# Low f16 parts of the second batch and the halves of the negated maxima made on POOL

### Which function is being tuned?

```python
# x: (2, 128, 16, 16). x = x + conv-like scan of a group norm; tokens t: (2, 256, 128)
qkv = einsum('bsh,oh->bso', layernorm(t), w_qkv)          # q, k, v: 8 heads of 16
attn = einsum('bhqd,bhkd->bhqk', q, k) / sqrt(16)
attn = softmax(attn + bias)                               # bias: pos*log(0.9) for pos <= 0, else 0
t = t + einsum('bso,co->bsc', attn @ v, w_out) + b_out
t = t + ffn(layernorm(t))                                 # table-like: bits of 16-channel windows
```

### Which lines change?

Three things. ACT copies q and k of tiles 2 and 3 from PSUM to SBUF as f32 (`qk32`) ahead of their high parts, and POOL subtracts the high parts from that copy, in place of DVE from PSUM; `v_part(2)` and `v_part(3)` no longer wait for low parts. The halves of the negated maxima of all four groups are made on POOL, in three instructions (one of them a scaled f32 copy, `shift32`) where DVE had two. In POOL's list the low parts stand ahead of `t1b`, the halves of groups 0 and 1 behind `t1b`, those of groups 2 and 3 behind `on` of groups 0 and 1.

```diff
@@ POOL
+            for t in range(HALVES, NT):
+                pool.wait_ge(s_qk32, t - HALVES + 1)
+                for o, parts in enumerate((q_parts[:, t, :, 1, :, :], k_parts[:, t, :, :, 1, :])):
+                    pool.wait_ge(s_hi, 2 * t + 1 + o)
+                    pool.tensor_tensor(parts, twice(qk32[:, t - HALVES, P * o:P * (o + 1)]),
+                                       (q_parts[:, t, :, 0, :, :], k_parts[:, t, :, :, 0, :])[o],
+                                       ALU.subtract).then_inc(s_lo1, 1)
+
             pool.wait_ge(s_bc, 48)
             for b in range(B):
                 pool.wait_ge(s_t1, b + 1)
                 for t in tiles(b):
                     pool.tensor_tensor(t1b[:, t, :], t1[:, t, :], bout_bc[:], ALU.add).then_inc(s_t1b, 1)
 
+            def shift_parts(g):
+                pool.wait_ge(s_max, HG * (g + 1))
+                link(pool.tensor_scalar(mparts[:, g, :, :, 0], negmax[:, g, :, :], 1 / SHIFT_UNIT, 0.0,
+                                        ALU.mult, ALU.add),
+                     pool.tensor_scalar(shift32[:, g, :, :], negmax[:, g, :, :], 1 / SHIFT_UNIT, 0.0,
+                                        ALU.mult, ALU.add))
+                pool.tensor_tensor(mparts[:, g, :, :, 1], shift32[:, g, :, :], mparts[:, g, :, :, 0],
+                                   ALU.subtract).then_inc(s_mp, 1)
+
+            shift_parts(0)
+            shift_parts(1)
             for g in range(NG - 1):
                 pool.wait_ge(s_rsum, g + 1)
                 pool.tensor_tensor(on[:, g, :, :], ...).then_inc(s_on, 1)
+                if g + 2 < NG:
+                    shift_parts(g + 2)
@@ ACT
             def high_parts(t):
                 act.wait_ge(s_qkv, t + 1)
+                if t >= HALVES:
+                    act.copy(qk32[:, t - HALVES, :], qkv_ps[:, t, 0:2 * P]).then_inc(s_qk32, 1)
                 act.copy(q_parts[:, t, :, 0, :, :], twice(qkv_ps[:, t, 0:P])).then_inc(s_hi, 1)
                 act.copy(k_parts[:, t, :, :, 0, :], twice(qkv_ps[:, t, P:2 * P])).then_inc(s_hi, 1)
 
             def v_part(t):
-                act.wait_ge(s_lo, 2 * t + 2)
+                if t < HALVES:
+                    act.wait_ge(s_lo, 2 * t + 2)
@@ DVE
                 dve.tensor_reduce(negmax[:, g, :, quadrant], ..., AX_X, ALU.max, negate=True).then_inc(s_max, 1)
-                if h % HG == HG - 1:
-                    dve.wait_ge(s_max, h + 1)
-                    if g == 0:
-                        dve.wait_ge(s_pad, 8)
-                    parts = [mparts[:, g, :, :, i] for i in range(2)]
-                    link(dve.tensor_scalar(parts[0], negmax[:, g, :, :], 1 / SHIFT_UNIT, None, ALU.mult))
-                    dve.scalar_tensor_tensor(parts[1], negmax[:, g, :, :], 1 / SHIFT_UNIT, parts[0],
-                                             ALU.mult, ALU.subtract).then_inc(s_mp, 1)
...
             largest(2)
-            low_parts(2)
             largest(3)
-            low_parts(3)
             largest(4)
@@ PE
             def transpose_stacks(g):
-                pe.wait_ge(s_lo, 2 * HALVES * (b + 1))
+                pe.wait_ge((s_lo, s_lo1)[b], 2 * HALVES)
@@ PE, scores_by_key, pairs c = 0 and 1
-                        pe.wait_ge(s_lo, 2 * HALVES * (c + 1))
+                        pe.wait_ge(s_lo, 2 * HALVES)
```

More of the change, by code:

```diff
@@ L102, in conv_attn_ffn @@
         q_parts = sb("q_parts", [P, NT, HEADS, 2, 2, HD], F16)
+        qk32 = sb("qk32", [P, HALVES, 2 * P])
         k_parts = sb("k_parts", [P, NT, HEADS, 2, 2, HD], F16)
@@ L109, in conv_attn_ffn @@
         negmax = sb("negmax", [P, NG, HALVES, HG])
+        shift32 = sb("shift32", [P, NG, HALVES, HG])
         mparts = sb("mparts", [P, NG, HALVES, HG, VW], F16)
@@ L176, in conv_attn_ffn @@
         s_hi, s_v, s_lo = sem("hi_ready"), sem("v_ready"), sem("lo_ready")
+        s_qk32, s_lo1 = sem("qk32_ready"), sem("lo_ready_second_batch")
         s_stacks, s_even, s_odd = sem("stacks_done"), sem("even_stacks"), sem("odd_stacks")
```

### Where does the old version spend its time?

One profiled execution on the slowest core, in us unless ns is written; L12 is line 12 of the kernel. 1 busy time (PEld: TensorE's weight loads), 2 busy tenths in 40 slices (PEclk: granted clock), 3 DMA queues, 4 the chain that ended last, 5 costly groups with the idle time before them and its releaser, 6 DMA issues.

```text
span 59.7 us, 938 instructions
## 1 busy us (share of the span) xinstructions
PE 38.6 (65%) x283; PEld 23.7 (40%) x283; DVE 43.9 (73%) x154; ACT 27.0 (45%) x59; POOL 23.4 (39%) x41
## 2 busy tenths in 40 slices
PE   0004679979969259926895897999597986900130
PEld 0004338625223147404681493597563445300100
DVE  1044772369969747999979999988789998699710
ACT  4300247963256377842999339348594000210010
POOL 4789006999999988910000003040000900060000
PEclk9999999999999999999999999999999999999555
DMA  0660100000000000000000000000000000010002
GB/s 0 165 186 8 44 0 0 0 0 0 0 0 5 0 0 0 0 5 0 0 0 11 0 0 0 0 0 0 0 0 0 11 0 0 0 67 21 0 0 88
DMA packets 1564, 0.91 MB, mean 15 GB/s; under 512 B 404, under 2 KB 1560, under 8 KB 1560
## 3 DMA queue, kind: packets, MB, share of 16 engines
q1 hardware_dynamic: 1104, 0.79, 4.3%
q10 hardware_dynamic: 456, 0.08, 0.6%
HBM read 0.60 MB, written 0.26 MB: 14 GB/s over the span
## 4 chain that ended last, share of the span: by engine, by line
DVE 43%; PE 29%; ACT 14%; issue 5%; DMA 5%; DVEq 0%
DVE negmax L623 5%; DMA x_sb<-in_x_dram 5%; PE ps L855 4%; PE ps L836 4%; PE ps L710 4%; ACT probs L392 3%; PE ps L805 3%; PE ps L871 3%; PE ps L838 3%; DVE q_parts L524 2%; DVE stacks L532 2%; DVE k_parts L526 2%; DVE xt L510 2%; DVE cand L583 2%; DVE xf L576 2%
## 5 line engine op out<-in xcount | busy, mean ns | idle before, releaser
L623 DVE TENSOR_REDUCE negmax<-ps 128x2 f32<-128x512 f32 x16 | 10.7, 675 | 1.2 <-PE ps L805 1.1
L392 ACT ACTIVATE probs<-ps 128x1024 f32<-128x1024 f32 x8 | 8.0, 1022 | 3.6 <-PE ps L838 3.5
L278 POOL TENSOR_TENSOR on<-pvq,rsum 128x256 f32<-128x256 f32 x3 | 1.9, 636 | 19.3 <-DVE rsum L547 19.3
L836 PE MATMUL ps<-stacks 128*128 128x256 f16 x32 | 7.0, 273 | 1.0 <-ACT stacks L379 1.0
L710 PE MATMUL ps<-warm 128*128 128x512 bf16 x23 | 7.1, 446 | 0.0
L805 PE MATMUL ps<-stacks 128*128 128x256 f16 x32 | 6.0, 273 | 1.0 <-ACT stacks L375 0.7
L838 PE MATMUL ps<-qmk,ident 128*128 128x256 f16 (+1 forms) x32 | 6.6, 246 | 0.0
L252 POOL MEMSET stacks<- 2x1024 f16 x4 | 3.8, 953 | 3.7 <-DVE xn L471 3.6
L855 PE MATMUL ps<-probs,v_aug 128*32 128x256 f32 x64 | 4.3, 384 | 0.8 <-ACT probs L392 0.5
L375 ACT COPY stacks<-ps 64x1024 f16<-64x1024 f16 x4 | 3.9, 1006 | 1.4 <-PE ps L781 1.3
L697 PE MATMUL ps<-cmv,group_avg 128*128 128x6 f32 x2 | 0.6, 354 | 5.3 <-DVE cmv L443 5.3
(11 more groups left out here) (124 smaller groups left out, 88.6 us busy)
## 6 DMA issues: line engine op xcount, KB each, us to landing
x_sb<-in_x_dram SPq DMA_DIRECT2D x1, 256.0 KB, 2.9
out_dram<-y_sb SPq DMA_DIRECT2D x2, 128.0 KB, 1.7
wqkv_sb<-in_L_attn_w_qkv_dram SPq DMA_DIRECT2D x1, 192.0 KB, 3.0
wout_sb<-in_L_attn_w_out_dram SPq DMA_DIRECT2D x1, 64.0 KB, 3.3
bout_bc<-in_L_attn_b_out_dram ACTq DMA_DIRECT2D x1, 64.0 KB, 4.1
params<-in_L_conv_ln_w_dram ACTq DMA_DIRECT2D x1, 1.0 KB
params<-in_L_conv_ln_b_dram ACTq DMA_DIRECT2D x1, 1.0 KB
params<-in_L_conv_dt_w_dram ACTq DMA_DIRECT2D x1, 0.5 KB
```

What stands on the lines that cost most here:

```text
L392: act.activation(probs[:, 2 * c:2 * c + 2, :, :].rearrange("p h k q -> p (h k q)"), s2_ps[c % 2].rearrange("p a n -> p (a n)"), ACT.Exp, s ...
L623: dve.tensor_reduce(negmax[:, g, :, quadrant], s1_ps[h % 2].rearrange("p (q k) -> p q k", q=HALVES), AX_X, ALU.max, negate=True).then_inc( ...
L836: pe.matmul(dst, kT[:, e, HW * b + P * t:HW * b + P * (t + 1)], qT[:, e, HW * b:HW * (b + 1)], start=True, stop=False)
```

### What were the times without the change?

| what | value |
|---|---|
| time, median of 2 runs (lowest to highest) | 62.03 us (61.2 to 62.85) |
| profiled execution, its own time | 61.46 us |
| its span in the profile | 59.7 us |
| busy PE / DVE / ACT / POOL | 38.6 / 43.9 / 27.0 / 23.4 us |
| chain that ended last, by engine | DVE 43%, PE 29%, ACT 14%, issue 5%, DMA 5% |

### What did the forecast say?

PE, in list order, waits at shift_rows(0); the delay of 2.35 less 0.3 is 2.05 us, carried through DVE's tail. 62.03 + 2.05 is 64.1, the profiled execution gives 63.5; forecast 63.8 us, range 62.4 to 65.6.

### What happened to the run time?

The kernel now needs 5.1% more time.

| what | before | after |
|---|---|---|
| time, median (lowest to highest) | 62.07 us (61.01 to 64.97), 10 runs | 65.8 us (64.01 to 66.05), 11 runs |
| ratio of the undisturbed runs | 1 | 1.0509, 95% interval 1.0434 to 1.0583 |
| profiled execution, its span | 59.7 us | 62.8 us |
| busy PE / DVE / ACT / POOL | 38.6 / 43.9 / 27.0 / 23.4 us | 39.9 / 41.6 / 27.3 / 28.2 us |

A forecast was written before the change was run, and what follows sets the result against it.

The forecast's parts named there:

- The queue on POOL: At shift_rows(0): POOL's low parts, t1b, then halves end at 29.6 against DVE's 27.25, 2.35 us late.
- What comes back: Behind the first shift: DVE goes straight from largest(7) to odd_stacks(3), giving back 0.3 us.
- DVE's relief up to the projection: Behind the give-back, worth little: residual(0) starts at 41.54 as PE's projection ends at 41.52, so PE sets that stage.
- the strongest way to the other side: From 30 to 41 us DVE's load sets the pace, giving back 1.6 us: 62.2 us; within 2% had chance 0.22.

### Why was the prediction right, and which term it lacked?

The main cause: POOL makes the halves of the first group's maxima only after four low parts (0.67 us each) and the four `t1b` additions (1.68 us), because they stand ahead in its list. PE's transpose of these halves (`shift_rows(0)`, the first shift), and with it the scores by key and the second batch's transposes, starts at 29.36 instead of 27.30 us. With the halves of the first group put ahead of `t1b`, and nothing else changed, the ratio to the kernel before falls from 1.0509 to 1.0029 (0.9985 to 1.0073).

- **The queue on POOL.** The prediction had the last low part end near 27.3, `t1b` end at 29.0, the halves at 29.6. The trace has 27.03, 28.66 and 29.30. The delay at `shift_rows(0)` was put at 2.35 us and measured 2.06; the low parts took 0.67 and not 0.7 us and began a little earlier. Right in mechanism, 0.29 us too large.
- **What comes back.** The prediction gave 0.3 us back, because DVE, without halves to make, goes straight from its eighth maximum to the stack copy behind it. Where the clock stays full, the second shift follows the first after 4.71 us instead of 5.04, which is 0.33 us less. The size was right, but by luck: that copy starts about when the second shift does (32.31 and 32.34 us in the kernel before) and can't bring it forward. What comes back is 0.59 us right behind the first shift, where DVE no longer makes the low parts of tile 3 (the scores by key start 0.96 us after it instead of 1.55); at the second shift about 0.3 us of this goes again, as PE waits 0.94 us for POOL's halves in place of 0.64 for DVE's.
- **Nothing more from DVE's relief up to the projection.** The prediction had PE's projection of the first batch set this stage. After the second shift the gaps are 4.35 and 4.82 us against 4.41 and 4.74 before, so DVE's shorter list buys nothing there, and the strongest way to the other side (1.6 us back) did not come true. DVE's residual does wait for PE's projection, for 0.55 us. But the projection sets the end of the stage only in part: it starts 2.85 us later than before (43.25 against 40.40), and DVE's work behind the copy of the fourth shift 3.10 us later (45.32 against 42.22), since PE waited 0.29 us for POOL's last halves, where before it had not waited.
- **The missing term: TensorE's clock.** The prediction's sum has a delay and a give-back and leaves the price of PE's work untouched. In the changed kernel's trace PE stands idle for 3.31 us ahead of the first shift, and 1.5 us after it resumes the granted clock falls to 0.50 (1.2 GHz) from 30.9 to 34.3 us. The gap between the first two shifts is 6.12 us; in the three other kernels with halves on POOL, where the clock there is full, it is 4.71. The difference, 1.41 us, is the price in that execution. With 13 dummy matmuls in the hole and nothing else changed, the clock stayed full and the ratio fell from 1.0509 to 1.0336, about 1.1 us of time. The sum 2.06 - 0.33 + 1.41 is 3.14 us, which is by construction how late the second shift is; the spans differ by 3.1 us and the ratio is worth 3.1 us, so it is carried to the end.
  The Trainium skill, "TensorE: Matmul & The Clock Gate", section "Why this matters for your kernels", advises against long PE-idle gaps between bursts of matmuls, since the engine then falls back to the half clock. The trace agrees: no fall behind the gap of 1.24 us in the kernel before, one behind 3.31 us.
  The times of the other executions say that this is no accident of the profiled one. Without the clock's term the loss would be 2.06 - 0.33 = 1.73 us, which makes 63.3 and 63.8 us from the two medians of the kernel before (61.54 and 62.07 us). None of the eleven runs of the changed kernel was below 64.01 us; two of the four with the dummy matmuls took 63.27 and 63.33.

So the direction was right and the time in range, but the forecast, 63.8 us or 1.8 us above the time before, was a little over half of what was lost: the term for the idle engine's clock was absent. By the ratio, 1.0509 times 62.03 is 65.2 us, near the top of the range of 62.4 to 65.6; the median of all eleven runs, 65.8 us, is just above it.

The two halves of the change, each alone, show that neither is bad. With only the low parts on POOL the kernel took 60.91 us against 61.54 (ratio 0.9908, 0.9873 to 0.9942). With only the halves on POOL it took 61.96 us (ratio 1.0063, 1.0012 to 1.0114). Neither has the queue: in the first nothing on PE's path stands behind `t1b`, in the second `t1b` is over before the maxima are. The loss is made by the two together. Not tried is the cost of `t1b` placed still later or split between low parts; and the size of the clock's term, 1.41 us, rests on one profiled execution, with the times beside it.

### What carries over to other kernels?

When work moves to an idle engine, look at the order of its list rather than at its busy share: put what another engine waits for ahead of what is needed much later, here 1.7 us of additions that nobody reads for another 15 us. A long hole in TensorE's row can be dearer than its length, since the matmuls behind it may run at half clock (here 1.4 us on top of a delay of 2.06); add a term for that, and look at the PEclk row behind the hole. And test the parts of a change singly: one half of this one was a gain of 0.9%.

### What did the runs show of the hardware?

- **An instruction of DVE held by POOL.** With the halves on DVE and the low parts on POOL, a 128x8 `scalar_tensor_tensor` with both inputs in SBUF took 0.60 us and ended 0.05 us after the POOL subtraction that it overlapped; in the kernel before it took 0.20 us, as did the later ones in the same trace (0.19). DVE's maxima over PSUM took 0.63 to 0.69 us whether POOL was reading or not. The Trainium skill, "SBUF — State Buffer", section "Who interferes with whom", says that a DVE instruction with two inputs in SBUF contends with a GpSimd instruction that reads SBUF, and that `tensor_reduce` on trn2 never contends. The trace agrees with both: 0.60 us against 0.20 for the first, 0.63 to 0.69 us throughout for the second.
- **The half clock can come without a long hole.** In the profiled execution of the kernel with the first group's halves ahead of `t1b`, four q/k/v matmuls took 2.90 us, where the changed kernel's trace has 1.53, and all behind them was 1.36 us later, although PE had stood idle for only 0.55 us just before. The same code ran ahead of them in both.

```profile
17.50 2.90 PE L778 MATMUL ps<-wT,xtT 128*128 128x384 f32 x4 [0.55 <-ACT xtT L373]
```
```profile
17.49 1.53 PE L778 MATMUL ps<-wT,xtT 128*128 128x384 f32 x4 [0.55 <-ACT xtT L373]
```

  The PEclk column of that stretch still shows 1.00 in the first trace, so here the matmuls' own durations say it and the clock row does not; that it was the clock is inferred from the ratio of the durations, 1.9. With the dummy matmuls the like happened at 22.3 to 25.7 us, behind 0.65 us of idleness, and there the granted clock was 0.52. Why the matmuls ran slow in these two executions stays open.
